# Two steps moved from VectorE to GpSimd and one to ScalarE in a fused attention and expert layer, and a new order on every engine

## The chip, the cores and the metric
The kernel runs on the eight cores of one Trainium2 chip. The batch of 32 images is split evenly, four images a core, and the cores do not talk to each other. The metric is the time on the device of the slowest core, in microseconds (us). The engines are called PE (TensorE), DVE (VectorE), ACT (ScalarE), POOL (GpSimd) and SP (SyncE, which here only issues transfers).

## What is computed
One block on images of 64 channels and 56 x 56 pixels, float32. First attention on pooled grids, whose result is resized and added to the image; then, per pixel (a token of 64 channels), a layer norm, a router that picks two of eight experts, and the experts:

```python
x = x + conv_ref(ln_c(x), ...)          # pools 16, 11, 8, 6, 4; attention 256 x 237; bilinear resize
t = to_tokens(x)
t = t + ffn_ref(ln_t(t), ...)
# ffn_ref:
probs = softmax(tokens @ router_w.T)
rw, re = top_k(probs, 2);  rw = rw / rw.sum(-1)
for e in range(8):
    h = gelu(tokens @ w1[e] + b1[e]);  y = h @ w2[e] + b2[e]
    out = out + combine[:, e:e+1] * y
```

Equal logits are ranked by the expert's number, as `top_k` does; that is what the products by rank are for.

## The kernel before
Two images lie side by side on the 128 partitions, so a core has two pairs; each pair's 3136 pixels are cut into seven chunks of 448, 14 chunks in all (c = 0 to 13). A chunk is four tiles of 112 pixels.

The first part (to about 100 us) normalises the images, pools them, convolves the pools and runs the attention of both pairs. The second part is a loop over the 14 chunks, several of which are in flight at a time. For chunk c its steps are, with the names they have in the order tables: `resize` (PE, attention back to pixels), `attention` (DVE, added to the image), `centre2` (PE, turns the chunk to tokens, takes off the mean and gives the logits), `square2` (ACT), `ssq2` (DVE, sums of the squares, and the copy of the logits), `scale` (POOL, one over the deviation), `scale_tokens` (DVE), `high` (ACT) and `low` (POOL, the rounded part and the rest), `back` (PE, eight transposes to channels), `tokens` (ACT). The route: `top` in six parts (DVE: largest, products by rank, pick, and again for the second), `gap` (POOL), `tanh` and `pair` (ACT), `expert_shares` (POOL), `rows` (PE, four transposes), `shares` (ACT), `store` and `spread` (SP: the shares to memory and back, spread over the partitions, in four transfers). The experts: `first` (PE, eight steps of two passes), `gelu` (ACT), `weigh` (DVE), `open` and `second` (PE, four steps, 64-column matmuls; each shows as four in the trace), `y` (DVE, added to the image), `out` (SP).

What sets the order is written out by hand: each engine runs a table (`ORDER_PE`, `ORDER_ACT` and so on) and then a body (`BODY_PE` and so on) that is repeated for the remaining chunks with the chunk number shifted (`repeated`). Engines run their queue strictly in order; semaphores (`after`) hold a step until what it needs is there. The centred chunk lies in two PSUM banks (`P_FA`, `P_FB`), which the transposes of the same chunk use again, so `centre2` of a chunk waits for `tokens` of the one before. `sq2`, `logit` and `ssq2` have one buffer each. `resize` and `rows` share one bank (`P_FC`).

Lines of the profile: `first` L1255, `second` L1277, `centre2` L1202, `back` L1240, `rows` L1213, `open` L1265 and L1268, `resize` L1228; `weigh` L1426, `y` L1434, `attention` L1352, sums of squares L1394, logit copy L1396, product by rank L1374, comparisons L1366 and L1384; `low` L1450, norm L1440 and L1443.

## Time and profile before

| | us |
|---|---|
| two timed runs | 281.74 and 286.29, median 284.01 |
| the profiled execution | 277.85 |
| span of its slowest core (core 2) | 275.9 |
| spans of the eight cores | 266.3 to 275.9 |
| busy in the span: PE, DVE, ACT, POOL | 241.0, 193.0, 169.6, 113.9 |

The span runs from the first to the last instruction of a core, and the profiled execution's own time is 1.95 us longer. The PE of the profile is its matmuls; weight loads run beside them and are counted apart. Matmuls are pipelined and their ends are modelled, so where PE's work is added up here it goes from start to start. Times are counted from the span's start.

### The profile page before, as it was taken

To read this page: it belongs to the slowest core of one execution; us is meant where nothing else is said; L and a number is where in the kernel's file an instruction comes from. 1 tells how busy PE (TensorE), PEld (TensorE's weight loads), DVE (VectorE), ACT (ScalarE), POOL (GpSimd) and SP (SyncE) were. 2 spreads that over 40 slices of the span, in tenths; PEclk is the share of its full clock that TensorE was granted. 3 is DMA by queue.
4 is the path that set the end of the run, shared out by engine and by line. 5 is a ranking of instruction groups with operands and counts; after the bars stand their busy time and mean duration, and the time that the engine had idled before them with its cause. 6 is when DMAs were issued, how large, how long until landed. Compare 5 with 4: busy or idle time off the path is not lost.

```text
span 275.9 us, 4765 instructions; the slowest of 8 cores (266.3 to 275.9 us)
## 1 busy us (share of the span) xinstructions
PE 241.0 (87%) x1380; PEld 170.7 (62%) x1380; DVE 193.0 (70%) x478; ACT 169.6 (61%) x388; POOL 113.9 (41%) x228
## 2 busy tenths in 40 slices
PE   3799187978978988889979999998999999999995
PEld 2798185847455864656649575765766756756551
DVE  0444894599457555367866779987888889889663
ACT  0643974455494135569755566876866867867852
POOL 6003476077003005345562454554654545645300
PEclk9999869955698557579995999999999999999999
DMA  6999400000000000067879271775565673673781
GB/s 148 251 299 313 148 1 0 2 0 1 0 2 0 0 2 1 1 121 163 204 145 236 69 247 56 276 241 179 237 185 193 216 244 140 228 248 131 257 273 70
DMA packets 16064, 38.14 MB, mean 138 GB/s; under 512 B 3028, under 2 KB 7988, under 8 KB 15800
## 3 DMA queue, kind: packets, MB, share of 16 engines
q1 hardware_dynamic: 16040, 37.86, 45.5%
q8 instruction: 11, 0.18, 0.3%
q14 instruction: 13, 0.11, 0.1%
HBM read 34.20 MB, written 3.65 MB: 137 GB/s over the span
## 4 chain that ended last, share of the span: by engine, by line
PE 47%; DVE 13%; issue 11%; DMA 10%; POOL 9%; ACT 7%; SPq 1%; DVEq 0%; POOLq 0%; ACTq 0%
PE ps L1255 10%; PE ps L1277 8%; PE ps L1202 5%; DMA poolm<-in_k_pool 4%; DMA prob<-rows 4%; DVE negmax L1088 3%; PE ps L601 3%; POOL rstd L1443 3%; DVE early L977 3%; PE ps L1240 3%; PE ps L530 3%; PE ps L1228 3%; POOL uts L1450 2%; PE ps L703 2%; PE ps L767 2%
## 5 line engine op out<-in xcount | busy, mean ns | idle before, releaser
L1333 ACT ACTIVATE ps<-ps,b 128x448 f32<-128x448 f32 x112 | 63.1, 602 | 6.5 <-PE ps L1255 6.3
L1255 PE MATMUL ps<-us,w1h 128*128 128x448 f32 x112 | 45.5, 407 | 4.6 <-DVE prob L1426 3.7
L1277 PE MATMUL ps<-prob,w 128*64 128x448 f32 x224 | 48.7, 552 | 0.0
L1255 PE MATMUL ps<-us,w1l 128*128 128x448 f32 x112 | 41.5, 370 | 0.0
L1426 DVE TENSOR_TENSOR prob<-ps,prob 128x448 f32<-128x448 f32 x56 | 33.2, 618 | 7.7 <-issue 4.6
L1426 DVE TENSOR_TENSOR prob<-ps,early 128x448 f32<-128x448 f32 x56 | 33.1, 617 | 4.7 <-ACT ps L1333 4.6
L1255 PEld LDWEIGHTS ps<-us,w1h 128*128 128x128 f32 x112 | 21.4, 191 | 21.3 <-issue 19.9
L576 PE MATMUL ps<-center,xp 128*112 128x128 f32 x112 | 21.1, 362 | 14.0 <-DVE xn L1040 9.3
L1450 POOL TENSOR_TENSOR uts<-sq,uts 112x512 fp32r<-112x512 f32 x14 | 18.4, 1311 | 25.3 <-ACT uts L1306 25.3
L576 PEld LDWEIGHTS ps<-center,xp 128*112 128x112 f32 x112 | 19.2, 251 | 15.2 <-issue 10.2
L1277 PEld LDWEIGHTS ps<-prob,w 128*64 128x64 f32 x224 | 14.5, 136 | 18.8 <-issue 14.4
L892 ACT ACTIVATE prob<-ps 119x512 f32<-119x512 f32 (+1 forms) x32 | 17.5, 597 | 13.0 <-PE ps L537 12.7
L1088 DVE TENSOR_REDUCE negmax<-ps 128x2 f32<-128x474 f32 x32 | 19.5, 643 | 6.2 <-PE ps L530 6.1
L1443 POOL TENSOR_TENSOR rstd<-varr,misc 112x8 f32<-112x8 f32 x14 | 23.1, 1652 | 1.1
L1326 ACT ACTIVATE us<-ps 128x448 fp32r<-128x448 f32 x28 | 14.0, 542 | 14.8 <-PE ps L1240 14.7
L1255 PEld LDWEIGHTS ps<-us,w1l 128*128 128x128 f32 x112 | 21.5, 192 | 1.1
L1202 PEld LDWEIGHTS ps<-center,xp 128*112 128x112 f32 x112 | 16.3, 199 | 8.5 <-DVE xp L1352 6.3
L530 PE MATMUL ps<-qk 32*128 32x238 f32 x64 | 16.7, 423 | 5.1 <-DVE negmax L1088 4.0
L1202 PE MATMUL ps<-center,xp 128*112 128x144 f32 x112 | 19.4, 322 | 0.7 <-DVE xp L1352 0.7
L1161 POOL TENSOR_TENSOR early<-early,planes 128x256 f32<-128x256 f32 x16 | 12.7, 792 | 17.1 <-ACT planes L1019 16.1
L1032 DVE TENSOR_REDUCE ssq<-sq 112x8 f32<-112x512 f32 x14 | 9.5, 681 | 14.5 <-ACT sq L792 14.5
L530 PEld LDWEIGHTS ps<-qk 32*128 32x128 f32 x64 | 11.7, 268 | 9.1 <-issue 7.6
(134 smaller groups left out, 450.9 us busy)
## 6 DMA issues: line engine op xcount, KB each, us to landing
early<-rows SPq DMA_DIRECT2D x28, 448.0 KB, 5.7
prob<-rows SPq DMA_DIRECT2D x28, 448.0 KB, 6.3
xp<-in_x SPq DMA_DIRECT2D x14, 224.0 KB, 9.1
out_x<-xp SPq DMA_DIRECT2D x14, 224.0 KB, 2.1
prob<-in_k_resize SPq DMA_DIRECT2D x1, 1792.0 KB, 11.4
poolm<-in_k_pool SPq DMA_DIRECT2D x1, 1015.0 KB, 11.7
den<-parts_rows SPq DMA_DIRECT2D x4, 128.0 KB, 5.5
rows<-exact SPq DMA_DIRECT2D x28, 14.0 KB
```

What stands on the lines that cost most here:

```text
L530: return nc.tensor.matmul(bank(score_bank(p, b, n), 128, NKE, 256 * g), qk[r, p, b, g, 128 * qt:128 * qt + 128], qk[r, p, b, g, NQ:NTE], s ...
L576: i = pe.matmul(bank(P_TOK[n % DEEP], TILE, 128, 128 * j), xp[:, p, at:at + TILE], center[:, 0:128], start=True, stop=True)
L892: act.activation(prob[0:n, b, u, a, :, :].rearrange("p g q -> p (g q)"), bank(exp_bank(p, b, m), n, 2 * NQ), ACT.Exp, scale=SCALE).then_in ...
L1088: dve.tensor_reduce(negmax[:, b, qt, row:row + 2], src, AX_X, ALU.max, negate=True).then_inc(max_ready, 1)
L1202: i = pe.matmul(bank((P_FA, P_FB)[j // 2], TILE, 144, 144 * (j % 2)), xp[:, p, at:at + TILE], center[:, :], start=True, stop=True)
L1255: i = pe.matmul(bank(P_Z[u % 4], 128, CHUNK), w[:, 128 * e:128 * e + 128], us[:, c % RING, b, :], start=(w is w1h), stop=(w is w1l))
L1277: pe.matmul(ps[C * b:C * b + C, P_Y, 0:CHUNK], w2[:, e, :], hidc[:, u % HIDC, :], start=False, stop=(e == EPAIRS - 1), skip_group_check=Tr ...
L1326: act.activation(us[:, c % RING, b, :], bank((P_FA, P_FB)[b], 128, CHUNK), ACT.Copy).then_inc(us_ready, 1)
L1333: act.activation(z, z, ACT.Gelu, bias=b1[:, u // 2:u // 2 + 1]).then_inc(hid_ready, 1)
L1426: dve.tensor_tensor(hidc[:, u % HIDC, :], bank(P_Z[u % 4], 128, CHUNK), weights[c % 2][:, u, :], ALU.mult).then_inc(hidc_ready, 1)
L1443: pool.tensor_tensor(rstd2[:, :], varr[:, :], misc[0:TILE, M_NEGHALF:M_NEGHALF + G], ALU.pow).then_inc(rstd2_ready, 1)
L1450: pool.tensor_tensor(uts[:, :, :, C:2 * C].rearrange("p j b c -> p (j b) c"), ut[:, :, :, :].rearrange("p j b c -> p (j b) c"), uts[:, :, ...
```

## The change
Three steps move, and all tables are new.

The product by rank, two a chunk, leaves `choose` on DVE and becomes a step `rank` of POOL. The copy of the logits out of PSUM leaves DVE and becomes a step `logit` of ACT. The sums of squares over 64 channels are cut in two: POOL adds the upper 32 squares to the lower (`fold`), and DVE sums 32.

```diff
+        def rank_equal(c, r):
+            pool = nc.gpsimd
+            after(pool, top_steps, ROUTE_STEPS * c + 6 * r + 2)
+            pool.tensor_tensor(pick[:, 2, :, :], pick[:, 2, :, :], rank, ALU.mult).then_inc(top_steps, 1)
...
         def choose(c, r):
-            after(dve, top_steps, n + 2)
-            dve.tensor_tensor(pick[:, 2, :, :], pick[:, 2, :, :], rank, ALU.mult).then_inc(top_steps, 1)
             after(dve, top_steps, n + 3)
...
-        def squares_and_logits(c):
+        def squares(c):
             dve = nc.vector
-            after(dve, sq2_ready, c + 1)
-            dve.tensor_reduce(ssq2[:, :], sq2.rearrange("p (g c) -> p g c", c=C), AX_X,
+            after(dve, folded, c + 1)
+            dve.tensor_reduce(ssq2[:, :], sq2.rearrange("p (g c) -> p g c", c=C)[:, :, 0:C // 2], AX_X,
                               ALU.add).then_inc(ssq2_ready, 1)
-            dve.tensor_copy(logit[:, :, :].rearrange("p (a j b) e -> p a j (b e)", a=2, j=2),
-                            centred()[:, :, :, 128:144]).then_inc(logit_ready, 1)
+        def logits_out(c):
+            act = nc.scalar
+            after(act, cen_ready, c + 1)
+            after(act, top_steps, ROUTE_STEPS * (c - 1) + 6)
+            act.activation(logit[:, :, :].rearrange("p (a j b) e -> p a j (b e)", a=2, j=2),
+                           centred()[:, :, :, 128:144], ACT.Copy).then_inc(logit_ready, 1)
...
+        def fold_squares(c):
+            pool = nc.gpsimd
+            after(pool, sq2_ready, c + 1)
+            halves = sq2.rearrange("p (g h c) -> p g h c", g=2 * TILES, h=2)
+            pool.tensor_tensor(halves[:, :, 0, :], halves[:, :, 0, :], halves[:, :, 1, :],
+                               ALU.add).then_inc(folded, 1)
...
 BODY_SP = [
-    ("spread", 4, 2), ("spread", 4, 3), ("store", 5), ("out", 3), ("spread", 5, 0), ("spread", 5, 1),
+    ("spread", 4, 1), ("spread", 4, 2), ("spread", 4, 3), ("store", 5), ("out", 0), ("spread", 5, 0),
 ]
```

How the tables move instructions shows best on PE and POOL in the loop. On PE, before, from a chunk's resize to the next chunk's centring (`us,w` is a pass of `first`, `prob,w` two columns' halves of `second`, x4 being two steps, `center` the centring, `eye,uts` the transposes):

```order
L1228 MATMUL ps<-resize,osplit 128x448 x2
L1255 MATMUL ps<-us,w1h 128x448
L1255 MATMUL ps<-us,w1l 128x448
L1277 MATMUL ps<-prob,w 64x448 x4
L1255 MATMUL ps<-us,w1h 128x448
L1255 MATMUL ps<-us,w1l 128x448
L1255 MATMUL ps<-us,w1h 128x448
L1255 MATMUL ps<-us,w1l 128x448
L1240 MATMUL ps<-eye,uts 128x112 x8
L1277 MATMUL ps<-prob,w 64x448 x4
L1202 MATMUL ps<-center,xp 112x144 x4
```

And on PE after, the same stretch of the loop, with the line numbers of the new file:

```order
L1241 MATMUL ps<-resize,osplit 128x448 x2
L1290 MATMUL ps<-prob,w 64x448 x4
L1268 MATMUL ps<-us,w1h 128x448
L1268 MATMUL ps<-us,w1l 128x448
L1253 MATMUL ps<-eye,uts 128x112 x8
L1268 MATMUL ps<-us,w1h 128x448
L1268 MATMUL ps<-us,w1l 128x448
L1290 MATMUL ps<-prob,w 64x448 x2
L1215 MATMUL ps<-center,xp 112x144 x4
L1290 MATMUL ps<-prob,w 64x448 x2
```

The two steps behind the transposes are now two lone ones, with the centring between them, and a first-layer step that stood between resize and second layer stands ahead of the resize.

On POOL, before, one period of the loop, from the norm of a chunk to the shares of the same chunk (`varr` and `rstd` are the norm, `uts` the low part, `top` the gap, `pick` and `share` the shares):

```order
L1440 TENSOR_TENSOR varr<-ssq,misc 112x8
L1443 TENSOR_TENSOR rstd<-varr,misc 112x8
L1450 TENSOR_TENSOR uts<-sq,uts 112x8x64
L1459 TENSOR_TENSOR top<-top 112x8
L1462 TENSOR_TENSOR top<-top,rstd 112x8
L1470 TENSOR_TENSOR pick<-pick,top 112x64 x2
L1481 TENSOR_TENSOR share<-pick 112x4x16
L1483 TENSOR_TENSOR share<-pick 112x4x2x8 x2
L1488 TENSOR_TENSOR share<-share 112x4x2x8 x2
```

And on POOL after, the same period:

```order
L1464 TENSOR_TENSOR sq<-sq 112x8x32
L1471 TENSOR_TENSOR varr<-ssq,misc 112x8
L1474 TENSOR_TENSOR rstd<-varr,misc 112x8
L1386 TENSOR_TENSOR pick<-pick,misc 112x64
L1481 TENSOR_TENSOR uts<-sq,uts 112x8x64
L1386 TENSOR_TENSOR pick<-pick,misc 112x64
L1490 TENSOR_TENSOR top<-top 112x8
L1493 TENSOR_TENSOR top<-top,rstd 112x8
L1501 TENSOR_TENSOR pick<-pick,top 112x64 x2
L1512 TENSOR_TENSOR share<-pick 112x4x16
L1514 TENSOR_TENSOR share<-pick 112x4x2x8 x2
L1519 TENSOR_TENSOR share<-share 112x4x2x8 x2
```

The fold stands at the head, and the two products by rank on either side of the low part.

## Rows read from the trace of the kernel before

**Rows 1.** Spans and mean granted clock, two of the eight cores.

```profile
core 2: 275.9 us, clock 0.889
...
core 4: 275.4 us, clock 0.870
```

**Rows 2.** Busy time by stretch: length, then each engine (instructions), clock, transfers' share, GB/s.

```profile
147.00:257.00 110.00, 108.66 (x590) 72.82 (x588) 92.58 (x256) 79.66 (x175) 56.45 (x123) 0.98 0.60 198
...
233.65:243.90 10.25, 10.25 (x59) 6.97 (x58) 9.08 (x26) 7.78 (x17) 5.59 (x13) 1.00 0.60 206
```

**Rows 3.** Waits of PE's matmuls, 150 to 258 us: total, times, longest.

```profile
PE ps L1255 <- DVE prob L1426: 1.3, 2, 0.9
```

**Rows 4.** Timeline of PE, one period: start, us, line, what.

```profile
234.25 0.93 PE L1240 MATMUL ps<-eye,uts 112*128 112x112 f32 x8
235.11 1.72 PE L1277 MATMUL ps<-prob,w 128*64 128x448 f32 x8
236.76 1.24 PE L1202 MATMUL ps<-center,xp 128*112 128x144 f32 x8
237.74 0.46 PE L1255 MATMUL ps<-us,w1h 128*128 128x448 f32 x1
...
240.66 0.37 PE L1255 MATMUL ps<-us,w1l 128*128 128x448 f32 x1
240.93 0.65 PE L1228 MATMUL ps<-resize,osplit 128*128 128x448 f32 x2
241.41 0.37 PE L1255 MATMUL ps<-us,w1h 128*128 128x448 f32 x1
...
244.49 0.93 PE L1240 MATMUL ps<-eye,uts 112*128 112x112 f32 x8
```

**Rows 5.** Timeline of PE round a lone step of the second layer.

```profile
131.12 0.36 PE L1255 MATMUL ps<-us,w1h 128*128 128x448 f32 x1
131.32 0.36 PE L1255 MATMUL ps<-us,w1l 128*128 128x448 f32 x1
131.61 0.97 PE L1277 MATMUL ps<-prob,w 128*64 128x448 f32 x4
132.51 0.47 PE L1255 MATMUL ps<-us,w1h 128*128 128x448 f32 x1
...
133.03 0.97 PE L1240 MATMUL ps<-eye,uts 112*128 112x112 f32 x8
```

**Rows 6.** Timeline of ACT and of POOL in that period.

```profile
240.24 0.55 ACT L1299 ACTIVATE shares<-ps 128x448 fp32r<-128x448 f32 x1
...
242.89 1.32 POOL L1450 TENSOR_TENSOR uts<-sq,uts 112x512 fp32r<-112x512 f32 x1 [1.53 <-ACT uts L1306]
```

**Rows 7.** Groups by line, 160 to 255 us: count, busy us, mean ns, idle before.

```profile
L1470 POOL TENSOR_TENSOR pick<-pick,top 112x64 f32<-112x64 f32 x18 | 5.0, 297 | 6.3 <-ACT top L1320 6.3
...
L1394 DVE TENSOR_REDUCE ssq<-sq 112x8 f32<-112x512 f32 x9 | 6.2, 684 | 0.4
...
L1374 DVE TENSOR_TENSOR pick<-pick,misc 112x64 f32<-112x64 f32 x19 | 4.2, 220 | 0.3
...
L1376 DVE TENSOR_REDUCE top<-pick 112x8 f32<-112x64 f32 x18 | 4.0, 220 | 0.6
...
L1396 DVE COPY logit<-ps 112x64 f32<-112x64 f32 x9 | 1.9, 215 | 0.0
```

**Rows 8.** Groups by line, whole span: the nearest rows for the new operations.

```profile
L1161 POOL TENSOR_TENSOR early<-early,planes 128x256 f32<-128x256 f32 x16 | 12.7, 792 | 17.1 <-ACT planes L1019 16.1
...
L818 ACT ACTIVATE early<-ps 128x66 f32<-128x66 f32 x2 | 0.5, 237 | 0.0
```

**Rows 9.** Timeline of DVE and of POOL at 121 us.

```profile
120.98 1.22 DVE L1374 TENSOR_TENSOR pick<-pick,misc 112x64 f32<-112x64 f32 x1
...
120.84 1.28 POOL L1450 TENSOR_TENSOR uts<-sq,uts 112x512 fp32r<-112x512 f32 x1 [2.00 <-ACT uts L1306]
```

**Rows 10.** Timeline of DVE, a wait for a transfer.

```profile
187.43 0.62 DVE L1426 TENSOR_TENSOR prob<-ps,prob 128x448 f32<-128x448 f32 x1 [1.24 <-issue]
```

More of the change, by code:

```diff
@@ new lines @@
+    ("resize", 1), ("shift", 1, 1), ("exp", 1, 0, 6), ("exp", 1, 0, 7), ("exp", 1, 1, 0), ("exp", 1, 1, 1),
+    ("exp", 1, 1, 2), ("exp", 1, 1, 3), ("exp", 1, 1, 4), ("exp", 1, 1, 5), ("pv", 1, 0, 0), ("back", 0),
+    ("pv", 1, 0, 1), ("centre2", 1), ("rows", 0), ("exp", 1, 1, 6), ("exp", 1, 1, 7), ("open", 0), ("pv", 1, 1, 0),
+    ("pv", 1, 1, 1), ("first", 0, 0), ("back", 1), ("resize", 2), ("first", 0, 1), ("first", 0, 2), ("first", 0, 3),
+    ("centre2", 2), ("first", 0, 4), ("first", 0, 5), ("rows", 1), ("first", 0, 6), ("second", 0, 0), ("first", 0, 7),
@@ new lines @@
+    ("prob", 1, 1, 1), ("prob", 1, 1, 2), ("high", 0), ("share_exp", 0), ("tokens", 0, 0), ("tokens", 0, 1),
+    ("prob", 1, 1, 3), ("prob", 1, 1, 4), ("prob", 1, 1, 5), ("square2", 1), ("logit", 1), ("shares", 0),
+    ("prob", 1, 1, 6), ("osum", 1, 0), ("prob", 1, 1, 7), ("gelu_table", 0, 0), ("high", 1), ("osum", 1, 1),
+    ("gelu", 0, 0), ("tokens", 1, 0), ("tokens", 1, 1), ("tanh", 1), ("pair", 1), ("gelu", 0, 1), ("gelu", 0, 2),
+    ("gelu", 0, 3), ("square2", 2), ("logit", 2), ("shares", 1), ("gelu", 0, 4), ("gelu", 0, 5), ("gelu", 0, 6),
@@ new lines @@
+    ("tokens", 4, 1), ("tanh", 4), ("pair", 4), ("gelu", 3, 0), ("logit", 5), ("square2", 5), ("gelu", 3, 1),
+    ("gelu", 3, 2), ("gelu", 3, 3), ("shares", 4), ("gelu", 3, 4), ("high", 5), ("gelu", 3, 5), ("gelu", 3, 6),
+    ("gelu", 3, 7), ("tokens", 5, 0), ("tokens", 5, 1), ("tanh", 5), ("pair", 5), ("gelu", 4, 0), ("logit", 6),
+    ("square2", 6), ("gelu", 4, 1), ("gelu", 4, 2), ("gelu", 4, 3), ("shares", 5), ("gelu", 4, 4), ("high", 6),
+    ("gelu", 4, 5), ("gelu", 4, 6), ("gelu", 4, 7), ("tokens", 6, 0), ("tokens", 6, 1),
@@ L230 @@
+    ("scale_tokens", 4, 1),
 ]
@@ new lines @@
+    ("plane_sum", 0, 8), ("resize_made", 0), ("plane_sum", 1, 1), ("plane_sum", 1, 2), ("plane_sum", 1, 3),
+    ("plane_sum", 1, 4), ("conv_small", 1, 0), ("plane_sum", 1, 5), ("plane_sum", 1, 6), ("conv_small", 1, 1),
+    ("conv_small", 1, 2), ("conv_small", 1, 3), ("conv_small", 1, 4), ("conv_small", 1, 5), ("plane_sum", 1, 7),
+    ("conv_small", 1, 6), ("plane_sum", 1, 8), ("conv_small", 1, 7), ("conv_small", 1, 8), ("onorm", 0, 0),
+    ("onorm", 0, 1), ("fold", 0), ("scale", 0), ("rank", 0, 0), ("low", 0), ("rank", 0, 1), ("gap", 0),
@@ new lines @@
+    ("expert_shares", 0), ("fold", 1), ("scale", 1), ("rank", 1, 0), ("low", 1), ("rank", 1, 1), ("gap", 1),
+    ("expert_shares", 1), ("fold", 2), ("scale", 2), ("rank", 2, 0), ("low", 2), ("rank", 2, 1), ("gap", 2),
+    ("expert_shares", 2), ("fold", 3), ("onorm", 1, 0), ("scale", 3), ("rank", 3, 0), ("onorm", 1, 1), ("low", 3),
+    ("rank", 3, 1), ("gap", 3), ("expert_shares", 3), ("fold", 4), ("scale", 4), ("rank", 4, 0), ("low", 4),
+    ("rank", 4, 1), ("gap", 4), ("expert_shares", 4), ("fold", 5), ("scale", 5), ("rank", 5, 0), ("low", 5),
@@ L241 @@
+    ("rank", 5, 1), ("gap", 5), ("expert_shares", 5), ("fold", 6), ("scale", 6), ("rank", 6, 0), ("low", 6),
 ]
 ORDER_SP = [
-    ("store", 0), ("spread", 0, 0), ("spread", 0, 1), ("sums_out", 1), ("spread", 0, 2), ("sums_in", 1),
-    ("spread", 0, 3), ("store", 1), ("parts_out", 1), ("spread", 1, 0), ("spread", 1, 1), ("parts_in", 1),
+    ("store", 0), ("spread", 0, 0), ("spread", 0, 1), ("sums_out", 1), ("spread", 0, 2), ("spread", 0, 3),
+    ("sums_in", 1), ("store", 1), ("parts_out", 1), ("spread", 1, 0), ("parts_in", 1), ("spread", 1, 1),
@@ L250 @@
+    ("spread", 3, 3), ("spread", 4, 0), ("spread", 4, 1), ("spread", 4, 2), ("store", 5), ("out", 0),
+    ("spread", 4, 3), ("spread", 5, 0), ("spread", 5, 1), ("spread", 5, 2), ("spread", 5, 3), ("store", 6),
+    ("out", 1), ("spread", 6, 0),
 ]
 BODY_PE = [
-    ("second", 1, 3), ("centre2", 4), ("first", 2, 2), ("first", 2, 3), ("first", 2, 4), ("rows", 3), ("open", 2),
-    ("first", 2, 5), ("first", 2, 6), ("resize", 5), ("first", 2, 7), ("second", 2, 0), ("second", 2, 1),
-    ("first", 3, 0), ("first", 3, 1), ("back", 4), ("second", 2, 2),
+    ("resize", 4), ("second", 1, 0), ("second", 1, 1), ("first", 2, 0), ("back", 3), ("first", 2, 1),
@@ L255 @@
+    ("second", 1, 2), ("centre2", 4), ("second", 1, 3), ("first", 2, 2), ("first", 2, 3), ("rows", 3),
+    ("first", 2, 4), ("open", 2), ("first", 2, 5), ("first", 2, 6), ("first", 2, 7),
 ]
 BODY_ACT = [
-    ("square2", 3), ("gelu", 1, 2), ("gelu", 1, 3), ("shares", 2), ("gelu", 1, 4), ("gelu", 1, 5), ("high", 3),
-    ("gelu", 1, 6), ("gelu", 1, 7), ("tokens", 3, 0), ("tokens", 3, 1), ("tanh", 3), ("pair", 3), ("gelu", 2, 0),
-    ("gelu", 2, 1),
+    ("tanh", 4), ("pair", 4), ("gelu", 3, 0), ("square2", 5), ("logit", 5), ("gelu", 3, 1), ("gelu", 3, 2),
```

185 lines of the change are left out of this document (85 added, 100 removed).

## Prediction

> **What bounds the kernel now.** I read the page first, then the spans of the cores, busy time by stretch, the waits of the loop, and last the timeline of one period of the expert loop on each engine. The slowest core, 2, is the one profiled [rows 1]. From 147 to 257 us it runs the expert loop; PE is busy 108.66 of those 110 us, and in the period from 233.65 to 243.90 (10.25 us, one chunk) for all of it, DVE for 9.08, ACT 7.78, POOL 5.59 [rows 2]. A busy PE can still be a waiting PE, so the starts decide. From 150 to 258 us its matmuls waited 1.3 us for DVE in all [rows 3]. And the starts of the period [rows 4] can be added up: a pass of the first layer takes 0.20 (131.12 to 131.32 in [rows 5]), two steps of the second layer 1.65 (235.11 to 236.76), the centring 0.98 (236.76 to 237.74), eight transposes 0.86 (234.25 to 235.11). The period is these, back to back, with a few tenths at the seams. So PE's own queue bounds the loop. DVE's largest idle piece is its wait for the second layer of PE, not the other way round.
>
> What the seams cost is the number this forecast hangs on. A lone step of the second layer between two first-layer steps stands at 131.61 [rows 5]. It lasts 0.90 (131.61 to 132.51), while in a run of two a step adds only 1.65 - 0.90 = 0.75: 0.15 for being alone. The pair of first-layer passes ahead of it takes 0.49 (131.12 to 131.61), the pair behind 0.52 (132.51 to 133.03), where two passes inside a run take 0.41: 0.08 and 0.11. One excursion from full matrices to the 64-column ones of the second layer and back thus costs 0.34 us, whatever it waits for.
> The Trainium skill, TensorEngine Tiling (Array Packing), Key Properties, says that a change of the tiling mode drains the TensorE; that speaks against this change, and the trace agrees in kind with 0.34 us per excursion. Were the page wrong here and the seams free, the sum below would be 3.1 us lower.
>
> **The change, part by part.**
> *PE's order.* From the centring of the third chunk to the end, the second layer is visited in 29 separate runs before and in 38 after: the loop body had two runs of two steps (behind the transposes and behind the first layer), now it has one run of two and two lone steps, on either side of the centring. 9 x 0.34 = +3.1 us. The work itself is the same.
> The old body put the resize straight behind a first-layer step, and there it waited for ACT's copy of the shares out of the bank it writes: that copy runs from 240.24 to 240.79 [rows 6], the resize starts at 240.93, and from 240.66 to 241.41 three starts take 0.75 instead of 3 x 0.205 [rows 4]. The new body puts two more first-layer steps ahead of it, so the copy is over: 9 x -0.13 = -1.2 us. If that seam is a weight load and no wait, it is 0. PE's queue: +1.9, between +1.9 and +3.1.
>
> *DVE loses work.* Per chunk: two products by rank, 0.22 each, the logit copy 0.215, and half of the sum of squares [rows 7]. That sum takes 684 ns on 512 elements and small reductions of 64 elements about 0.22, so 256 elements should take about 0.42, between 0.34 (half) and 0.68: 0.26 saved. Together 1.0 us a chunk, 10% of DVE. Nothing on PE's path waits for it in the loop, so it turns into a longer wait of DVE for the second layer: 0. If DVE were the bound it would be worth up to the rival below.
>
> *ACT gets the logit copy.* The nearest row is a PSUM copy of 128x66, 237 ns [rows 8]. ACT has 10.25 - 7.78 = 2.5 us to spare a chunk, and the copy is needed only behind three expert products of DVE: 0. Without that cover 14 x 0.24 = 3.4.
>
> *POOL gets fold and rank.* Rank: 112x64 on POOL takes 297 ns [rows 7], two a chunk. The first stands ahead of the low part while ACT still writes the high part, the second behind it, ahead of the gap, which ACT answers only behind its two token copies: 0. Fold, 112x256 from SBUF: between 0.66 (half of the low part's 1.32 on 512, [rows 6]) and 1.32 (the strided halves as slow as the whole); the nearest row is 128x256 in 792 ns [rows 8]; I take 0.75. It lies on the chain centring, squares, fold, sum, norm, scale, high, low, back. Before, that chain runs from 236.76 to 244.21 (the low part from 242.89, [rows 6]), 7.45, and PE comes to the transposes at 244.49, so 0.28 are to spare [rows 4]. After: 7.45 + 0.75 + 0.07 for the hand-over - 0.26 = 8.0. PE needs 7.73 from the centring to the transposes (236.76 to 244.49). After, a lone step with its seams comes in between (0.75 + 0.34), one first-layer step falls out (0.41) and the wait of the resize too (0.13): 8.3. The transposes would still not wait, with 0.2 to 0.3 to spare: 0. With a fold of 1.32 the chain takes 8.6 and they wait 0.3 a chunk, in some nine chunks +2.7. A late fold delays the scaled tokens, and through them the first layer of two chunks on.
> The Trainium skill, SBUF — State Buffer, section "SBUF: two separate sides", says that VectorE with two SBUF inputs and a GpSimd instruction that reads SBUF lock each other out for a whole instruction. The trace agrees once: a product by rank that started at 120.98 took 1.22 us, as the low part ran from 120.84 to 122.12, against 0.22 for the mean of its line in the loop [rows 7, 9]. In the new order the second comparison for equality falls beside the low part; by that rule DVE would lose, by an estimate from the low part's 1.32, about 0.6 us a chunk there, less than the 1.0 it was given, so the sum stays.
>
> *SP's queue.* Outputs now stand five chunks behind the stores, where in the written-out part before they stood among the four spreads of a chunk. Once in the profiled run DVE waited 1.24 us for such a spread, at 187.43 [rows 10]. I take a third of it, -0.4; bounds 0 and -2.5 (two such stalls on the slowest core). In the entry the inverted sums go ahead of the second spread of chunk 1 rather than behind it; the third, for which DVE waits there, has the same bytes ahead of it either way: 0, within 1 us.
>
> *The first half.* The same operations in another order on queues that wait on each other in turn; the added outputs and transfers are none. The one step I can follow: the variance matmul goes directly behind the centring of the pooled grids: -0.2. For the first chunk the centring no longer waits for the attention sum, about 0.6 early, and the fold and the sum behind the last query shift give it back. -0.3 in all, bounds -2 and +2.
>
> Sum: +1.9 - 0.4 - 0.3 = +1.2 us. On the profiled execution, 277.85 (span 275.9 and 1.95 around it), that is 279.0; on the median of the two timed runs, 284.01, it is 285.2. The three times of this kernel average 282.0, which with 1.2 gives 283.2. I predict 283.
>
> **Rivals.**
> *DVE was the real bound* (faster). If the seams on PE are its waits for expert products, loads taken off DVE shorten the loop. For: DVE is busy 9.08 of 10.25. Against: 1.3 us of PE waits in 108 us, and the lone step costs the same 0.90 in other places. PE without its two excursions and the wait of the resize needs 10.25 - 0.68 - 0.13 = 9.4. At 9.6 a chunk, nine chunks give -5.9, with the rest -6.6: 276.
> *The chain through POOL becomes the bound* (slower). Place: the transposes wait for the low part, since fold and rank queue on POOL behind the shares of the chunk before. It decides from about 0.75 us of lateness beyond the layout above (0.25 to spare, then 9 x 0.5 = 4.5, with 1.2 together 2% of 284). At 1.0 it gives 9 x 0.75 + 1.2 = +8: 290. For: every hand-over on POOL lies now on one chain. Against: the fold alone would have to take 1.5, twice the nearest row.
> *The clock.* Core 4 ran at a mean granted 0.870 against 0.889 of core 2 with almost the same span [rows 1]; a denser or thinner attention stage could move the stretches at the lower of the two levels. +-5 us: 278 or 288. Nothing in the order says which.
> *The change does nothing*: the work taken off DVE becomes idle time, and PE's seams hide in waits. 282.
>
> **How the numbers follow.** Forecast, with no change that shows: 0.62 with the last rival in it; DVE the bound 0.18; the chain 0.13; the clock 0.07, half each way. About 2% is what a measurement of this kernel tells from no change. Faster 0.21, within 2% 0.62, slower 0.17. The range reaches from the fast rival to the slow one, which leaves out the worse half of each: 276.5 to 290. The likeliest case alone has 279 to 287.
>
> **What would show it.** Right: the period of the loop at 10.4 to 10.6 instead of 10.25; lone second-layer steps of 0.90 beside the centring; DVE busy about 8.2 of it, its idle time before the sum of the experts up by a microsecond; no gap between the first-layer step and the resize; transposes that start when PE reaches them. Wrong: a period under 10 (then DVE was the bound), or transposes that wait for the low part (then the chain is), or a fold well off 0.75. If the period is as I say and the time is not, the difference lies before 147 us.

## The result and the profile after

The changed kernel takes 282.99 us (median of 11 executions, 282.06 to 286.67), the one before 278.35 (median of 10 executions, the two timed runs above among them, 275.22 to 286.29). The ratio is 1.024, 95% interval 1.0195 to 1.028: slower by 2.4% or 6.6 us, where no change that shows was forecast. The interval is well clear of 1, and its lower end lies at the 2% that the forecast counted as no change. (A few executions of either are lengthened by a lower clock on one half of the chip; ratios leave them out, and so differ from those of the medians.) The profiled execution took 284.24 us. Two of its cores, to hold against [rows 1], and PE's clock in 40 slices of the slowest, core 2, in tenths of full speed:

```profile
core 2: 282.4 us, clock 0.861
...
core 6: 280.9 us, clock 0.903
```

```profile
PEclk9899595555568755779999999999999999999999
```

The slowest core had the lower clock from the 7th slice to the 12th, a stretch of 41 us. Its first query shift comes at 68.5 us, where it came at 61.4 on the slowest core before. Core 5 is like it (68.8); on the other six that shift lies between 60.3 and 63.2. The loop is seen in a period of that core (as in [rows 2]) and in its timeline (as in [rows 4] and [rows 6]):

```profile
221.30:231.76 10.46, 10.46 (x59) 6.76 (x57) 8.63 (x22) 7.97 (x19) 6.92 (x16) 1.00 0.60 198
```

```profile
220.40 0.97 PE L1290 MATMUL ps<-prob,w 128*64 128x448 f32 x4
...
221.30 1.24 PE L1215 MATMUL ps<-center,xp 128*112 128x144 f32 x8
...
222.46 0.97 PE L1290 MATMUL ps<-prob,w 128*64 128x448 f32 x4
...
223.25 0.74 POOL L1464 TENSOR_TENSOR sq<-sq 112x256 f32<-112x256 f32 x1
223.37 0.47 PE L1268 MATMUL ps<-us,w1h 128*128 128x448 f32 x1
223.51 0.62 DVE L1457 TENSOR_TENSOR xp<-ps,xp 128x448 f32<-128x448 f32 x1 [1.25 <-PE ps L1290]
...
226.72 0.37 PE L1268 MATMUL ps<-us,w1l 128*128 128x448 f32 x1
226.92 0.56 PE L1241 MATMUL ps<-resize,osplit 128*128 128x448 f32 x2
227.41 1.72 PE L1290 MATMUL ps<-prob,w 128*64 128x448 f32 x8
...
228.00 1.27 POOL L1481 TENSOR_TENSOR uts<-sq,uts 112x512 fp32r<-112x512 f32 x1 [1.16 <-ACT uts L1319]
...
228.60 0.75 DVE L1379 TENSOR_TENSOR pick<-pick,top 112x64 f32<-112x64 f32 x1
...
229.58 0.93 PE L1253 MATMUL ps<-eye,uts 112*128 112x112 f32 x8
```

The period is 10.46 us, and most of the signs named ahead are there: lone steps of 0.90 beside the centring (220.40 to 221.30, 222.46 to 223.37), the resize without a gap (226.72 to 226.92), a fold of 0.74, transposes that start 0.3 us behind the end of the low part with no wait. The two signs of DVE fell short: it is busy 8.63 us and not 8.2, and it is idle 1.25 us ahead of the experts' sum where it was 0.77 in the period of the kernel before, half a microsecond more and not a whole one. So the larger part of the time went elsewhere. The table has stretches between the first starts of certain steps, read from the timelines, each the median of the eight cores of the profiled execution:

| stretch, us | before | after | longer by |
|---|---|---|---|
| start to the first image's query shift | 61.5 | 62.1 | 0.6 |
| to the second image's first query shift | 28.4 | 31.2 | 2.8 |
| to the first centring | 11.5 | 10.9 | -0.6 |
| to the third centring | 21.7 | 24.0 | 2.3 |
| to the fifth centring | 23.1 | 21.9 | -1.2 |
| to the last centring (nine periods) | 94.0 | 95.7 | 1.7 |
| to the end | 29.0 | 30.1 | 1.1 |

To the third centring the rows add up to 5.1 us, where the forecast had -0.3; the loop and the end take 2.8 more. Two rows are no measure of the change, by the runs of the next section. The start to the first shift took 60.6 to 62.9 us there, with no relation to the order, and the stretch from the third to the fifth centring 21.8 to 23.9 us with the old order in it and 21.8 to 23.7 with the new one. (In the kernel before, DVE waits for transfers in that stretch, on core 1 1.3 us for the sums of attention and 1.2 for weights.) Steadier is the time from the first image's query shift to the third centring: 61.6 us in the kernel before, and in e8, e12 and e17, which leave that part as it is; 66.1 in the changed kernel and 64.6 in e6, which has the same order there. So the change lengthens this part by 3.0 to 4.5 us.

### The profile page after: what moved, and what is told of

It reads as the page before. It is cut to its first block, busy times and chain, and to the rows that moved or that the text cites. A ratio compares the mean times of both kernels' runs of the same rounds, so it can differ in the third digit from the quotient of the medians.

```text
span 282.4 us, 4792 instructions; the slowest of 8 cores (270.8 to 282.4 us)
## 1 busy us (share of the span) xinstructions
PE 250.6 (89%) x1380; PEld 171.2 (61%) x1380; DVE 186.6 (66%) x436; ACT 171.9 (61%) x402; POOL 131.2 (46%) x270
## 4 chain that ended last, share of the span: by engine, by line
PE 41%; DVE 18%; POOL 18%; issue 11%; ACT 6%; DMA 4%; SPq 1%; POOLq 0%; DVEq 0%; ACTq 0%
PE ps L1290 6%; POOL rstd L1474 6%; PE ps L1268 6%; PE ps L606 5%; DVE negmax L1095 3%; PE ps L1215 3%; PE ps L535 3%; PE ps L708 3%; PE ps L581 3%; POOL sq L1464 2%; DVE pick L1379 2%; DVE early L984 2%; PE ps L1253 2%; PE ps L772 2%; DVE prob L1449 2%
## 5 line engine op out<-in xcount | busy, mean ns | idle before, releaser
L1346 ACT ACTIVATE ps<-ps,b 128x448 f32<-128x448 f32 x112 | 63.9, 602 | 9.6 <-PE ps L1268 9.5
L1290 PE MATMUL ps<-prob,w 128*64 128x448 f32 x224 | 50.7, 557 | 0.0
L1268 PE MATMUL ps<-us,w1h 128*128 128x448 f32 x112 | 46.3, 413 | 1.4 <-ACT osum L904 0.8
L581 PE MATMUL ps<-center,xp 128*112 128x128 f32 x112 | 19.4, 339 | 15.0 <-DVE xn L1047 11.0
L581 PEld LDWEIGHTS ps<-center,xp 128*112 128x112 f32 x112 | 17.5, 231 | 16.3 <-issue 11.9
L1290 PEld LDWEIGHTS ps<-prob,w 128*64 128x64 f32 x224 | 13.1, 135 | 18.4 <-issue 15.3
L1474 POOL TENSOR_TENSOR rstd<-varr,misc 112x8 f32<-112x8 f32 x14 | 23.1, 1652 | 1.1
L535 PE MATMUL ps<-qk 32*128 32x238 f32 x64 | 18.0, 448 | 5.1 <-DVE negmax L1095 3.9
L1170 POOL TENSOR_TENSOR early<-early,planes 128x256 f32<-128x256 f32 x16 | 10.6, 665 | 23.8 <-ACT planes L1026 23.0
L1215 PEld LDWEIGHTS ps<-center,xp 128*112 128x112 f32 x112 | 15.3, 189 | 9.7 <-issue 5.7
L606 PEld LDWEIGHTS ps<-poolm,xn 112*128 112x128 f32 x112 | 18.1, 252 | 1.2 <-issue 1.2
L535 PEld LDWEIGHTS ps<-qk 32*128 32x128 f32 x64 | 12.7, 286 | 9.7 <-issue 7.2
```

Of the source, the lines that this page charges most:

```text
L535: return nc.tensor.matmul(bank(score_bank(p, b, n), 128, NKE, 256 * g), qk[r, p, b, g, 128 * qt:128 * qt + 128], qk[r, p, b, g, NQ:NTE], s ...
L581: i = pe.matmul(bank(P_TOK[n % DEEP], TILE, 128, 128 * j), xp[:, p, at:at + TILE], center[:, 0:128], start=True, stop=True)
L606: i = pe.matmul(place.rearrange("p (a r) -> p a r", a=2)[:, :, 0:length], xn[:, (CHUNKS * p + k) % DEEP, 128 * j:128 * j + 128], poolm[:, ...
L1215: i = pe.matmul(bank((P_FA, P_FB)[j // 2], TILE, 144, 144 * (j % 2)), xp[:, p, at:at + TILE], center[:, :], start=True, stop=True)
L1268: i = pe.matmul(bank(P_Z[u % 4], 128, CHUNK), w[:, 128 * e:128 * e + 128], us[:, c % RING, b, :], start=(w is w1h), stop=(w is w1l))
L1290: pe.matmul(ps[C * b:C * b + C, P_Y, 0:CHUNK], w2[:, e, :], hidc[:, u % HIDC, :], start=False, stop=(e == EPAIRS - 1), skip_group_check=Tr ...
```

## The experiments

All runs in one table. The stretches are medians over the cores of one profiled execution: from the first image's query shift to the group norm of the second image (its centring), from the first to the third centring, from the last centring to the end; the period is the commonest one in the loop. e15 and e16 have one execution each and no ratio; of e18 two can be compared, 281.35 and 283.32 us, too few for one.

| run | ratio | shift to norm | centring 1 to 3 | period | end |
|---|---|---|---|---|---|
| before | 1 | 8.3 | 21.7 | 10.24 | 29.0 |
| after | 1.024 (1.020 to 1.028) | 9.1 | 24.0 | 10.46 | 30.1 |
| e1 old first part | 1.013 (1.003 to 1.023) | 8.3 | 23.9 | 10.46 | 29.6 |
| e2 new first part | 1.008 (1.003 to 1.014) | 9.1 | 21.5 | 10.23 | 29.7 |
| e3 new order alone | 1.028 (1.016 to 1.040) | 9.1 | 23.8 | 10.64 | 30.8 |
| e4 moves alone | 1.064 (1.049 to 1.079) | 8.3 | 22.6 | 11.89 | 31.7 |
| e5 TensorE's old entry | 1.036 (1.025 to 1.047) | 8.3 | 30.4 | 10.46 | 31.6 |
| e6 second layer grouped | 1.033 (1.026 to 1.040) | 9.1 | 24.2 | 10.70 | 31.1 |
| e7 e5 and e6 | 1.044 (1.036 to 1.051) | 8.3 | 30.4 | 10.70 | 30.9 |
| e8 before, split | 1.035 (1.027 to 1.043) | 8.3 | 21.6 | 11.56 | 31.0 |
| e9 old to third centring | 1.013 (1.009 to 1.018) | 8.3 | 22.6 | 10.46 | 30.1 |
| e10 shift ahead | 1.023 (1.015 to 1.031) | 9.1 | 23.9 | 10.46 | 30.2 |
| e11 before, shift behind | 0.999 (0.993 to 1.005) | 8.3 | 22.0 | 10.23 | 29.3 |
| e12 before, resize later | 1.011 (1.003 to 1.018) | 8.3 | 21.7 | 10.40 | 29.0 |
| e13 two exchanges | 1.020 (1.011 to 1.030) | 9.1 | 23.5 | 10.46 | 31.8 |
| e14 before, new entry | 1.008 (1.002 to 1.014) | 8.3 | 23.8 | 10.24 | 29.1 |
| e15 new first half | | 9.1 | 21.6 | 10.24 | 29.0 |
| e16 new second half | | 8.3 | 21.8 | 10.24 | 29.3 |
| e17 before, opening later | 1.003 (0.999 to 1.007) | 8.3 | 21.7 | 10.24 | 29.0 |
| e18 taps ahead | | 8.4 | 24.4 | 10.46 | 30.8 |

### The moved steps and the new order apart (e3, e4)

e3 has the new tables without the three steps, e4 the old tables with them:

```diff
 e4, the kernel before:
-    ("top", 4, 1), ("scale_tokens", 4, 0), ("scale_tokens", 4, 1), ...           DVE
+    ("scale_tokens", 4, 0), ("scale_tokens", 4, 1), ("top", 4, 1), ...
-    ("gap", 2), ("expert_shares", 2), ("scale", 3), ("low", 3),                   POOL
+    ("gap", 2), ("expert_shares", 2), ("fold", 3), ("scale", 3), ("rank", 3, 0), ("low", 3), ("rank", 3, 1),
-    ("square2", 3), ...                                                           ACT
+    ("square2", 3), ("logit", 3), ...
```

> The tables of the changed kernel with the three moved steps taken out of them, so that DVE ranks, copies the logits and adds the squares itself as before. If the orders made the loss (theory A), it is all here: ratio 1.020 to 1.03, loop period 10.4 to 10.6 us as in the changed kernel, or longer, since the order counts on a DVE with 1 us less to do per chunk. If the moved steps made it (theory D: POOL's chain of fold, scale and low part, and ACT's copies, stand on the path where the second half begins and ends): ratio 1.00 to 1.01, period at most 10.3.

> The three moved steps alone, in the order of the kernel before: on POOL the fold ahead of the scale, the ranks behind the scale and behind the low part; on ACT the logits' copy behind the squares; DVE's order is the same but for the choice of the first expert, which stands behind the two scalings of the tokens, since it now waits for POOL's rank. TensorE's order isn't touched. Theory A: ratio 0.995 to 1.003, loop period 10.25 as before (DVE's freed 1.0 us per chunk buys nothing, POOL's chain is hidden). Theory D: the moved steps cost 2 us or more by themselves, ratio 1.008 or above, with TensorE waiting for DVE's tokens or POOL's low part in each chunk. Rival: DVE was the real bound, and the period falls below 10.0, ratio 0.99 or less.

The order alone made 2.8%, as much as the whole change. The moves alone made 6.4%, none of it ahead of the first centring and most of it in the loop, at 11.89 us a chunk. In e4 TensorE waits in each chunk (waits of PE on core 3, 160 to 255 us: total, times, longest):

```profile
PE ps L1346 <- DVE prob L1527: 7.5, 8, 1.1
```

The timeline of that core shows for what:

```profile
201.95 1.28 POOL L1559 TENSOR_TENSOR uts<-sq,uts 112x512 fp32r<-112x512 f32 x1 [1.23 <-ACT uts L1397]
202.03 1.28 DVE L1482 SCALAR_TENSOR_TENSOR pick<-pick,logit 112x64 f32<-112x64 f32 x1
...
203.23 1.14 DVE L1527 TENSOR_TENSOR prob<-ps,early 128x448 f32<-128x448 f32 x2
...
203.99 0.45 PE L1346 MATMUL ps<-us,w1h 128*128 128x448 f32 x1 [1.08 <-DVE prob L1527]
```

The choice of the first expert, which now waits for POOL's rank, falls beside POOL's low part and takes 1.28 us (1.15 in the mean of the loop); in the changed kernel the same operation takes 0.22. The expert products queue behind it, and TensorE behind them. This is the lock that the Trainium skill describes (SBUF — State Buffer, section "SBUF: two separate sides"), here on the path. So both theories were half right: the loss of the change is in its order, but the moves aren't free; the new order makes room for them (period 10.46 with them, 10.64 without).

### The first part (e1, e2, e15, e16, e18)

e1 puts the old order into the changed kernel up to the second image's first query shift, e2 the new one into the kernel before; e15 and e16 do e2 in halves, cut at the second image's group norm. One place, which e18 puts back alone:

```diff
 e18, the changed kernel, DVE:
-    ("max", 0, 0, 6), ("max", 0, 0, 7), ("max", 0, 1, 0), ("add", 0, 0), ("max", 0, 1, 1),
-    ("conv", 1, 1), ("max", 0, 1, 2), ("conv", 1, 2), ("max", 0, 1, 3), ...
+    ("max", 0, 0, 6), ("conv", 1, 1), ("max", 0, 0, 7), ("max", 0, 1, 0), ("conv", 1, 2), ("add", 0, 0),
+    ("max", 0, 1, 1), ("max", 0, 1, 2), ("max", 0, 1, 3), ...
```

> The changed kernel, but every step up to the first query shift of the second image (on TensorE, and what ACT, DVE and POOL do up to there) stands in the order of the kernel before. The changed kernel is 6.6 us slower (ratio 1.024). Theory A, the loss beyond the loop's 1.9 us was made by the new order of the part ahead of the loop: the first centring of the second half, at 103.5 us (median of the cores) in the changed kernel and 101.5 in the one before, comes back by 1 to 2 us, and the ratio falls to about 1.018. Theory B, the first part's order is worth nothing and its centring came later only by the granted clock of that execution: ratio 1.022 to 1.026. Theory C, all of it was order in this part, the rest of the changed kernel being even with before: ratio 1.00 to 1.005.

> The kernel before, but the steps of the first part (the same ones as in the run above) stand in the order of the changed kernel: the reverse of it. Theory A: 1 to 2 us slower than before, ratio 1.004 to 1.008. Theory B: ratio 1.000 within the measurement. Theory C: ratio about 1.02.

> The kernel before, with the new order of the first part only up to the group norm of the second image (its centring on TensorE, its squares on ACT). Theory E1, the longer stretch at 1.2 GHz near 57 us is made here, where scores and exponentials of the first image stand: some of the eight cores show 20.5 us and another 3.4 us instead of 17.1 us, and need 31 to 32 us instead of 28.4 from the first image's first query shift to the second's. Theory E2, it is made behind the group norm: 28.4 us here on every core but those with a stretch of 30.7 us.

> The kernel before, with the new order of the first part only from the group norm of the second image to its first query shift (projection, selections, the first scores of the second image). Theory E1: 28.4 us on every core, or up to 29.0 by the 0.6 us that the new order takes on cores with a stretch of 17.1 us. Theory E2: some cores with 20.5 and 3.4 us at 1.2 GHz, and 31 to 32 us there.

> The changed kernel with one exchange on DVE: the taps 1 and 2 of the second image's convolution stand ahead of the add of the first query shift, as in the kernel before, and not among the row maxima behind it. Theory: they are why TensorE's scores wait for DVE's maxima there: first query shift to the second image's group norm 9.1 to 8.2 to 8.5 us, first to second image's query shift 28.4 to 28.7 us on cores with a stretch of 17.1 us at 1.2 GHz, none with 20.5 and 3.4 us; ratio 1.024 to 1.014 to 1.019. Rival: another step of the new order makes it, 9.0 to 9.1 us, stretches of 20.5 us on some cores, ratio 1.022 to 1.026.

The new first part costs 0.8% in e2 (0.3 to 1.4), and the shift-to-norm stretch is 9.1 us in every kernel with the new first half and 8.3 in every one with the old. Besides, that half goes with a longer stretch of TensorE's lower clock on some cores. In e15 (busy time by stretch, 12 to 16 us behind the query shift, columns as in [rows 2]) core 0 is back at the higher clock where core 1 still has the lower one:

```profile
75.70:79.70 4.00, 4.00 (x40) 1.58 (x39) 1.37 (x4) 2.58 (x6) 0.00 (x0) 0.88 0.02 4
```

```profile
73.00:77.00 4.00, 4.00 (x22) 1.28 (x22) 1.04 (x3) 1.50 (x3) 0.00 (x0) 0.51 0.00 0
```

On core 1 the stretch at 1.2 GHz near 57 us lasts 20.5 us and another of 3.4 follows, for 17.1 on core 0, and from shift to shift it needs 32.0 us instead of 29.1. Over all profiled executions, by their records of the granted clock, 18 of the 56 cores with the new first half have this longer stretch and 3 one of 41 us, and none of the 96 with the old one has either. But 13 of those 96 have one of 30.7 us (2 of the 56). By the time itself, 21 of the 56 cores need more than 30.5 us from shift to shift, and 13 of the 96; and 10 of the 12 executions with the old half hold such a core, as all 7 with the new one do. So what the added ones cost the slowest core can't be read from their number. In e2 the median core is longer by 1.3 us than in the kernel before, over the executions behind the ratio, and the slowest one by 2.3: something beyond the 0.8 us that every core loses reaches the time, and the clock is the likely cause, not a tested one.

Ahead of that place the scores wait for DVE's row maxima (waits of PE, e15, core 0, 63.2 to 73.2 us; core 1 has the same waits, so they don't tell the two cores apart):

```profile
PE ps L600 <- DVE negmax L1158: 0.7, 2, 0.4
```

e18 shows that two convolution taps moved behind the query shift's add make these waits and 0.7 of the 0.8 us: with the taps back the shift-to-norm stretch is 8.4 us, and 28.4 from shift to shift. That the taps make the longer stretch of the lower clock as well isn't shown: one core of the eight still has it, and with 18 of 56 that can be chance. The span of e18, 276.6 us as the median of the cores, isn't shorter than the 276.5 of the changed kernel, since what follows took as much more in that execution (1.5 us from the third to the fifth centring, 0.4 in the entry, 0.7 in the end): the place is shown, its worth in the time is not.

### The entry (e5, e7, e9, e10, e11, e13, e14)

From the second image's first shift to the third centring, attention ends and the expert loop begins. In e5 TensorE alone has the old order there, in e9 all engines (and the old first part), in e14 the kernel before has the new order on all engines, without the moves. Single exchanges:

```diff
 e10, the changed kernel, TensorE (e11 is the reverse in the kernel before):
-    ("centre2", 0), ("resize", 1), ("shift", 1, 1),
+    ("shift", 1, 1), ("centre2", 0), ("resize", 1),
 e13, the changed kernel, TensorE:
-    ("pv", 1, 0, 0), ("back", 0), ("pv", 1, 0, 1), ... ("back", 1), ("resize", 2),
+    ("pv", 1, 0, 0), ("pv", 1, 0, 1), ("back", 0), ... ("resize", 2), ("open", 0), ... ("back", 1),
```

> The kernel before (no moved steps), with the steps between the second image's first query shift and the third centring in the order of the changed kernel on TensorE, ACT, DVE and POOL. Theory A, the joint order makes the entry's loss without the moved steps: first to third centring 21.7 to 23.5 to 24.0 us, ratio 1.005 to 1.010. Rival, it is the new order only together with the loop's order behind it: below 22.3 us, ratio below 1.003.

> The changed kernel with everything up to the third centring in the order of the kernel before, on TensorE, ACT, DVE and POOL together (e5 changed TensorE alone, and there TensorE and ACT then waited for each other: first to third centring 30.4 us); the moved steps stand in it as in e4 (where first to third centring took 22.6 us, against 21.7 in the kernel before and 24.0 in the changed one). The loop and the end are those of the changed kernel. Theory A, the joint order of the entry makes its loss: 22 to 23 us there, ratio 1.004 to 1.010. Rival, the entry's loss comes from what the loop's order puts ahead of it, or the moved steps: 23.5 us or more, ratio 1.012 or above.

> The changed kernel with the first part in the old order (as in e1) and, besides, TensorE's steps from there to the third chunk's centring in the order of the kernel before: the second image's second query shift stands ahead of the first centring again, the resize of chunk 1 behind the first transposes back, that of chunk 2 ahead of the first open sum. ACT, DVE and POOL keep the new order there. Theory A, the entry's loss (first to third centring 24.0 us in the changed kernel and 23.9 in e1, 21.7 in the one before, 23.8 in e3 without the moved steps) is TensorE's order: it falls to 21.5 to 22.5, ratio 1.003 to 1.008 where e1 had 1.0126. Rival, it is the order on ACT and DVE, whose exponentials and adds stand behind other steps: it stays above 23.3, ratio 1.010 to 1.015.

> Both of it: e5 with the grouped second layer of e6, so the moved steps and the new loop, less the three things that theory A holds guilty. Theory A: ratio 0.992 to 0.999, period 10.1 to 10.2 us (10.25 in the kernel before), first to third centring 21.5 to 22.5. Rival (the losses aren't of these places, or one of them comes back elsewhere): ratio 1.005 or above.

> The changed kernel with one exchange: the second image's second query shift stands ahead of the first centring (and of the resize behind it), as in the kernel before. DVE's add of that shift came 1.2 us behind the squares of the first centring, where it came 2.2 us ahead of them in the kernel before. Theory A', this exchange is what the entry lost: the add comes 2.5 to 3.5 us earlier, first to third centring falls from 24.0 to 22 to 23 us, ratio 1.016 to 1.020. Rival, the exponentials behind it wait for something else (ACT, where they stand behind the copy of the logits and the squares): the add comes earlier and the third centring at the same time, 23.5 to 24.2 us, ratio 1.022 to 1.026.

> The kernel before with the reverse exchange: the first centring and the resize of chunk 1 stand ahead of the second image's second query shift. Theory A': the add comes 2 to 3.5 us later, first to third centring rises from 21.7 to 23 to 24 us, ratio 1.003 to 1.008. Rival: no change there (21.5 to 22), ratio 0.998 to 1.002.

> The changed kernel with two exchanges on TensorE in the entry: the fourth value product of the second image's first head pair (pv 1,0,1) stands ahead of the first transposes back, where TensorE waits for POOL's low part anyway, and the resize of chunk 2 ahead of the first open sum, where it waits for ACT's exponentials; both as in the kernel before. By the trace of core 0 the changed kernel lost 1.2 us from the transposes back to the second centring (3.55 us for 2.37, the product of 1.9 us between them) and 0.4 us from the second expert input to the third centring (3.10 for 2.73). Theory A'', these places are the loss: first to third centring 24.0 to 22.3 to 22.8 us, ratio 1.017 to 1.021. Rival, what TensorE gains there it waits for ACT later: 23.6 us or more, ratio 1.022 to 1.026.

e14 shows that the entry's order costs 2.1 us from the first to the third centring (21.7 to 23.8), less the 0.6 by which the first centring comes earlier, with neither the moves nor the rest of the new order. Its time is 0.8% longer (0.2 to 1.4), and its median core by 1.2 us, over the executions behind the ratio; yet in the profiled execution the loss is made up by the fifth centring (45.7 us from the first, as before), so where it goes on to the end isn't shown. e9 gets 1.3 us back, and the 0.9 left are the moved steps in the old order (e4 has 22.6 too), but its time is no better than that of e1. One place is seen on core 0 (timelines of PE, before and after): a value product of 1.9 us stands between the transposes and the second centring.

```profile
110.78 1.29 PE L1240 MATMUL ps<-eye,uts 112*128 112x112 f32 x8
111.84 0.65 PE L1228 MATMUL ps<-resize,osplit 128*128 128x448 f32 x2
113.21 0.62 PE L1202 MATMUL ps<-center,xp 128*112 128x144 f32 x3 [0.72 <-DVE xp L1352]
```

```profile
110.21 1.76 PE L1253 MATMUL ps<-eye,uts 112*128 112x112 f32 x8 [0.17 <-POOL uts L1481]
111.89 1.93 PE L708 MATMUL ps<-prob,val 119*32 119x256 f32 x16
113.76 0.82 PE L1215 MATMUL ps<-center,xp 128*112 128x144 f32 x2
```

But e13, which moves it, gets only 0.5 us of 2.3 back, and the place of the shift is worth 0.1 to 0.4 (e10, e11). So none of the exchanges tried on TensorE holds the loss, and which steps, of ACT, DVE or several engines together, do stays open. e5 was my worst forecast, 30.4 us for 22: with one engine in the old order and the others in the new, TensorE's second centring waits for ACT's tokens and ACT's exponentials wait for TensorE (waits of ACT and of PE, e5, core 0, 105 to 133 us):

```profile
ACT prob L970 <- PE ps L615: 2.9, 1, 2.9
```

```profile
PE ps L1288 <- ACT us L1412: 3.8, 1, 3.8
```

Here the order couldn't be undone on one engine alone; e7 has the same 30.4.

### The loop (e6, e8, e12, e17)

```diff
 e6, the changed kernel, TensorE (9 chunks):
-    ("second", 1, 2), ("centre2", 4), ("second", 1, 3),
+    ("centre2", 4), ("second", 1, 2), ("second", 1, 3),
 e8, the kernel before (8 chunks):
-    ("second", 1, 2), ("second", 1, 3), ("centre2", 4),
+    ("second", 1, 2), ("centre2", 4), ("second", 1, 3),
 e12, the kernel before (7 chunks):
-    ("first", 2, 6), ("resize", 5), ("first", 2, 7),
+    ("first", 2, 6), ("first", 2, 7), ("resize", 5),
 e17, the kernel before (10 chunks):
-    ("rows", 3), ("open", 2), ("first", 2, 5),
+    ("rows", 3), ("first", 2, 5), ("open", 2),
```

> The changed kernel with one exchange in the loop: the third step of the 64-column second layer stands behind the centring instead of ahead of it, next to the fourth, in the 9 chunks from the sixth centring on, so that TensorE goes to 64 columns twice per chunk, as in the kernel before, and not three times. Theory A (an excursion costs 0.34 us): the period falls from 10.46 to 10.1 to 10.2 us, fifth to last centring from 95.7 us to 92.8 to 93.5, ratio 1.012 to 1.016 where the changed kernel had 1.024. Rival (the number of excursions is hidden, DVE's or POOL's chain sets the period): period 10.4 to 10.5, ratio 1.022 to 1.026.

> The kernel before with the reverse exchange: in the 8 chunks from the seventh centring on, the centring stands between the third and the fourth step of the second layer, which follow each other there otherwise; one excursion more in each of them and nothing else. Theory A: 8 x 0.3 = 2.4 us more from the fifth to the last centring (94.0 to about 96.4), ratio 1.006 to 1.011. Rival (the excursion is hidden by other waits): ratio 0.998 to 1.002.

> The kernel before, with the resize of the chunks 7 to 13 one step of the first layer later, where it needn't wait for ACT's copy of the shares (0.13 us each time by the waits of TensorE in the kernel before). By the sum: 7 x 0.13 = 0.9 us less from the fifth to the last centring (94.0 to 93.1), ratio 0.996 to 0.998. Rival: the wait only hid others, 94.0 and ratio 1.000.

> The kernel before, with one step of the first layer between the shares' transposes and the opening of the second layer's sum in 10 chunks, as in the loop of the changed kernel, where the opening takes TensorE 0.612 us instead of 0.695. Theory P (TensorE's sum sets the period): 10.24 to 10.16 us, ratio 0.996 to 0.998. Theory W (the order hides waits of the first layer for DVE, as e12 showed, where a saving of 0.13 us turned into a loss of 0.15): period 10.25 or above, ratio 1.000 or above.

In e8 (timeline of PE, core 0) the centring stands between two lone steps:

```profile
235.81 0.97 PE L1299 MATMUL ps<-prob,w 128*64 128x448 f32 x4
237.04 1.23 PE L1224 MATMUL ps<-center,xp 128*112 128x144 f32 x8 [0.26 <-DVE xp L1374]
238.21 0.97 PE L1299 MATMUL ps<-prob,w 128*64 128x448 f32 x4
239.11 0.47 PE L1277 MATMUL ps<-us,w1h 128*128 128x448 f32 x1
...
239.83 0.36 PE L1277 MATMUL ps<-us,w1l 128*128 128x448 f32 x1
240.56 0.44 PE L1277 MATMUL ps<-us,w1h 128*128 128x448 f32 x1 [0.37 <-DVE prob L1448]
240.84 0.36 PE L1277 MATMUL ps<-us,w1l 128*128 128x448 f32 x1
```

From 235.81 to 239.11 these are 3.30 us, for 2.63 with the steps together (235.11 to 237.74, [rows 4]): 0.34 for the excursion, as priced, and 0.33 in which the centring waits for DVE. Nearly all the rest of the 1.32 us that a chunk loses is a wait as well, of the first layer for DVE's products: two passes start 0.73 and 0.28 us behind the ones before them (239.83, 240.56, 240.84) instead of 0.20, which is 0.61. The other cores show the same two waits (waits of PE, core 3, 160 to 245 us; only the time in which PE does nothing counts in them):

```profile
PE ps L1277 <- DVE prob L1448: 2.5, 7, 0.4
PE ps L1224 <- DVE xp L1374: 1.4, 6, 0.3
```

In e6, where an excursion is saved, the centring now comes ahead of ACT's tokens and waits for them (core 3, same view), and the period rises to 10.70. The other way to group the steps, both ahead of the centring as in the old loop, wasn't run:

```profile
PE ps L1238 <- ACT us L1362: 2.8, 8, 0.4
```

e12 says the same of the resize. In the kernel before (timeline of PE, core 0) and in e12:

```profile
212.52 0.37 PE L1255 MATMUL ps<-us,w1l 128*128 128x448 f32 x1
212.78 0.65 PE L1228 MATMUL ps<-resize,osplit 128*128 128x448 f32 x2
213.27 0.37 PE L1255 MATMUL ps<-us,w1h 128*128 128x448 f32 x1
```

```profile
213.62 0.37 PE L1277 MATMUL ps<-us,w1l 128*128 128x448 f32 x1
214.04 0.45 PE L1277 MATMUL ps<-us,w1h 128*128 128x448 f32 x1
214.32 0.37 PE L1277 MATMUL ps<-us,w1l 128*128 128x448 f32 x1
214.53 0.57 PE L1250 MATMUL ps<-resize,osplit 128*128 128x448 f32 x2
```

The gap ahead of the resize is gone (214.32 to 214.53). But without the resize ahead of it, the last first-layer step stands 0.42 us behind the one before instead of 0.20. It starts 0.14 us behind the end of a product of DVE (213.28 and 0.62), and in e12 48 of the 56 such steps from 160 to 235 us start within 0.2 us of such an end:

```profile
213.28 0.62 DVE L1448 TENSOR_TENSOR prob<-ps,early 128x448 f32<-128x448 f32 x1
```

The resize had covered that wait. The period is 10.40, not 10.1. e17 saves nothing either, but by no wait (timeline of PE, core 0):

```profile
211.41 0.55 PE L1235 MATMUL ps<-eye,share 112*128 112x112 f32 x4
211.73 0.45 PE L1277 MATMUL ps<-us,w1h 128*128 128x448 f32 x1
212.02 0.36 PE L1277 MATMUL ps<-us,w1l 128*128 128x448 f32 x1
```

The opening is shorter by 0.09 us, and the pass that now follows the shares' transposes takes 0.29 instead of 0.20: the gap only moved. No run beat the kernel before.

## Why the prediction was wrong

**The step that failed** is "The first half ... -0.3 in all, bounds -2 and +2". From the first query shift to the third centring, for which that step answers, it was +4.5 us in the changed kernel and +3.0 in e6, beyond its bounds. e2 and e14 put the two pieces into the kernel before, and each alone makes 0.8%. Which steps inside the pieces lose the time is known only for the two taps (0.7 us, by the median core); the rest stays open. I followed two steps of a part in which the order changes on every engine, and took the rest as even. Inside it, "about 0.6 early, and the fold and the sum ... give it back" was right to the first centring (0.6 us less from the shift to it) and missed what follows: 2.3 us more to the third.

**SP's queue** was given -0.4 with "bounds 0 and -2.5", so a loss was left out. With the outputs five chunks behind the stores, five of them instead of two stand ready behind the last weights. On core 6 (SP and then DVE and PE, timelines; then the landing times of its transfers from 262 us on; then PE's clock):

```profile
266.19 12.60 SPq L1630 DMA_DIRECT2D out_x<-xp  x5
```

```profile
269.76 0.62 DVE L1449 TENSOR_TENSOR prob<-ps,prob 128x448 f32<-128x448 f32 x1 [5.31 <-issue]
```

```profile
270.54 0.61 PE L1268 MATMUL ps<-us,w1h 128*128 128x448 f32 x1 [2.77 <-DVE prob L1449]
```

```profile
prob<-rows SPq DMA_DIRECT2D x4, 448.0 KB, 7.0
```

```profile
266.40:270.00 3.60, 1.37 (x6) 0.67 (x4) 0.23 (x1) 1.13 (x2) 0.00 (x0) 1.00 0.94 223
270.00:274.00 4.00, 3.46 (x10) 3.07 (x11) 3.05 (x6) 1.19 (x2) 0.00 (x0) 0.58 1.02 388
```

The last four weights landed in 7.0 us, the longest of the eight cores (5.6 to 7.0, for 4.9 to 6.0 in the kernel before); DVE's product started after 5.31 us of idle time, TensorE waited 2.77 of them, and its clock fell to the lower level. From the last centring to the end this core took 33.9 us instead of 29; the median core took 30.1, and TensorE's waits there were at most 0.9 us on the other seven. Such a fall of the clock ahead of the end shows on 13 of the 80 cores with the new loop and end, and on none of the 80 with the old. No run moved the outputs alone, so that they are the cause is read from the trace and not tested.

**The loop** was sized right: +1.9 for nine chunks, measured 9 x (10.46 - 10.24) = 2.0. The excursion is 0.34: from 220.40 to 223.37 it is 2.97 us for 2.63. By the Trainium skill, TensorEngine Tiling (Array Packing), Key Properties, a change of mode drains the TensorE, and the trace goes on agreeing with it in kind. The wait of the resize for ACT's copy was read rightly too: in the kernel before, 43 of the 59 resizes behind a first-layer pass from 160 to 235 us start 0.14 us behind the end of that copy, in the changed one none within 0.5. What doesn't follow is that taking such a wait away is worth its length: in e12 the same move ended in the next wait and lost 0.16 a chunk. In the new order as a whole no such wait stands behind it.

**POOL and ACT** were right where the order makes room for them: fold 0.74 for 0.75, no wait of the transposes, DVE's comparison 0.75 beside the low part and 0.22 away from it. DVE's busy time is 8.63 and not 8.2 us, of which that lock makes 0.5; the forecast named the lock and left it out of the 8.2. (Its "Together 1.0 us" is 0.9 by its own terms, which is what the 8.2 uses.) "0" for the moves held in the new order alone; e4 is the price without that cover.

**The clock** had 0.07 as a rival of either sign. It is a likely part of the answer, in the main with one sign: longer stretches of the lower clock on 21 of 56 cores with the new first half, and falls ahead of the end on 13 of 80. What they cost the time wasn't measured apart.

**The absolute time**, 283 forecast and 282.99 measured, agrees by accident: the base was taken at 282.0, and the kernel before measured 278.35.
